# A recurrent-state copy on VectorE, moved ahead of the scaling of the next rows in the first chunk of each sequence

## The chip, the cores and the metric

The kernel runs on one core of one Trainium2 chip. The metric is the device time of one execution in microseconds. The names of the engines in the profile are PE (TensorE matmuls), PEld (TensorE weight loads), DVE (VectorE), ACT (ScalarE), POOL (GpSimd) and SP (the engine that issues the DMAs).

## What is computed

A retention block is followed by a feed-forward block whose weights and activations are quantized. There are 16 sequences of 512 rows with 512 columns.

```
x = x + retention(layernorm(x), ctx, ctx)      # 16 heads of 32, causal, decaying
x = x + ffn(layernorm(x))

retention: scores = (q @ k.T) * decay_mask ;  out = scores @ v     # q, k rotated (xpos)
ffn:       gate = silu(bitlinear(x, w_gate)) ;  up = bitlinear(x, w_up)
           bitlinear(gate * up, w_down)
bitlinear: rows quantized to 8 bits by 127 / max|row|, weights to -1, 0, 1
```

## The kernel before, in words

The 512 rows of a sequence are cut into four chunks of 128 rows, so that there are 64 tiles. Retention is computed chunk by chunk: inside a chunk by masked scores, and across chunks by a state of 32x32 per head (`st`). `state` (PE, line 861) multiplies the rotated keys of a chunk with its context rows into `st_ps`, a corner of the PSUM tile `gu_ps[:, 1]`. `update_state` (DVE) brings that to SBUF: in chunk 0 it copies it (line 570), in chunks 1 and 2 it adds it to the old state (line 572), in chunk 3 it does nothing. `attend_state` (PE, line 847) uses the state in chunks 1 to 3.

The work is a software pipeline written out by hand. Each engine has a queue of its own and goes through the same steps `s`. In step `s` the retention works on tile `n = s + 3`, while the feed-forward part works on tile `s` and the down projection on tile `s - 2`. Engines wait for each other on semaphores, and what stands in a queue behind a waiting instruction waits with it.

TensorE goes through a step in this order: first half of `gate` (line 903), `scores` (822), first half of `up` (915), second half of `gate`, `attend` (838 for the early queries, then 861, 869 and 847), second half of `up` (915), `transpose_attn` (894), `down` (929), and `transpose_qk` of the next tile (794 and 798). In chunk 0, `attend` puts the state product (861) ahead of the late queries (869), and there is no 847. In chunks 1 and 2 it is 869, 861, 847.

The second half of `up` writes over `st_ps`, since that is a part of the bank that it fills. So it waits for the state to be out of it:

```python
wait(pe, prod_done, t.times(2, half))
n = t + LAG
if half == 1 and n.exists() and n.chunk() < CH - 1:
    wait(pe, state_updated, n.states(n.chunk() + 1))
```

VectorE goes through a step in this order: layernorm statistics, `mask_scores` (560, two instructions), `product(s, 0)` (610, gate times up), `scale_x(n - 1)` (593, 595 and 598, three instructions that find the largest value of the rows of tile `n - 1` and from it the factor `aqs`), `update_state(n)` (570 or 572), `max_h(s, 0)` (616), `floor_h` (624), `product(s, 1)` (610), `max_h(s, 1)`, `scale_h` (631, 634, 636), `residual(n)` (577), `finish(s - 2)` (646), and small statistics. `scale_x` waits for ScalarE's `ln2_apply` (line 413), and its result `aqs` is used by ScalarE's `round_x` (418), which stands in ScalarE's queue behind `copy_attn` (399). `convert_x` (425) and a transposing DMA from the SP queue follow; the tile that they prepare is multiplied two steps later.

The first three tiles go through `early_step` instead, where other work (the rounding of the weights) is mixed in. It has its own call of `update_state`, and so the copy of tile 0 stands there.

Of the kernel before, what the change touches and what calls it, by code (L numbers as in the profile page):

```python
# [65 lines left out]
def wait(eng, sem, value):  # L66
    if value <= 0:
        return
    eng.wait_ge(sem, value)
# [8 lines left out]
def retention_bitffn_kernel(nc, x, ctx_in, w_gate_t, w_up_t, w_down_t, tables, causal, out):  # L78
# [4 lines left out]
    with ctx:  # L83
# [135 lines left out]
        def early(s):  # L219

            return s.k < 0
# [296 lines left out]
        def _(dve):  # L518
            v = nc.vector

            def ln1_stats(n):
                slot = n.k % 4
                wait(dve, x_loaded[slot], n.uses(4, 16) + 16)
                v.bn_stats(bn1[:, :], x_sb[:, slot, :]).then_inc(bn1_done, 1)

            def ln1_wait(n):
                wait(dve, bn1_done, n.times(1, 1))

            def ln1_aggregate(n):
                v.bn_aggr(mv1[:, n.k % 2, :], bn1[:, :]).then_inc(mv1_done, 1)  # L530
# [23 lines left out]
            def mask_scores(n, pair):  # L554

                if n.k == 0:
                    dve.wait_ge(causal_loaded, 16)
                wait(dve, attn_done, n.times(1, 0))
                wait(dve, scores_done, n.times(1, 1))
                v.tensor_tensor(sm[:, 2 * pair:2 * pair + 2, :], at_ps[:, 2 * pair:2 * pair + 2, :],  # L560
                                causal_sb[:, :, :], ALU.mult).then_inc(masked, 1)

            def update_state(n):
                c = n.chunk()
                if c == CH - 1:
                    return
                wait(dve, state_product, n.states(c + 1))
                wait(dve, attn_done, n.times(1, 0))
                if c == 0:
                    v.tensor_copy(st[:, 0, :], st_ps).then_inc(state_updated, 1)  # L570
                else:
                    v.tensor_tensor(st[:, c % 2, :], st_ps, st[:, (c - 1) % 2, :], ALU.add).then_inc(state_updated, 1)
# [6 lines left out]
            def ln2_stats(n):  # L579
                slot = n.k % 8  # L580
                wait(dve, x2_done, n.times(1, 1))
                v.bn_stats(bn2[:, :], x2[:, slot, :]).then_inc(bn2_done, 1)
# [7 lines left out]
            def scale_x(n):  # L590
                slot = n.k % 8
                wait(dve, xn2_done, n.times(1, 1))
                v.tensor_reduce(amax[:, :], xn2[:, :], AX.X, ALU.max, apply_absolute_value=True).then_inc(amax_done, 1)
                wait(dve, amax_done, n.times(1, 1))
                v.tensor_scalar(astep[:, slot:slot + 1], amax[:, :], 1.0 / QMAX, 1e-5 / QMAX,
                                ALU.mult, ALU.max).then_inc(astep_done, 1)
                wait(dve, astep_done, n.times(1, 1))
                v.reciprocal(aqs[:, n.k % 2:n.k % 2 + 1], astep[:, slot:slot + 1]).then_inc(aqs_done, 1)

            def scales(n):  # L600

                v.tensor_tensor(sgu[:, n.k % 4, :], wdq[:, GATE:UP + 1], astep[:, n.k % 8:n.k % 8 + 1].to_broadcast([P, 2]),
                                ALU.mult).then_inc(gu_scales, 1)

            def product(t, half):
                wait(dve, up_done, t.times(2, half + 1))
                wait(dve, silu_done, t.times(2, half + 1))
                if half == 0:
                    wait(dve, hq_done, t.times(1, -1))
                v.tensor_tensor(pr[:, t.k % 2, 1024 * half:1024 * (half + 1)], gu_ps[:, 1, :], gs[:, half, :],  # L610
                                ALU.mult).then_inc(prod_done, 1)

            def max_h(t, half):

                wait(dve, prod_done, t.times(2, half + 1))
                v.tensor_reduce(pmax[:, half:half + 1], pr[:, t.k % 2, 1024 * half:1024 * (half + 1)], AX.X, ALU.max,  # L616
                                apply_absolute_value=True).then_inc(pmax_done, 1)

            def floor_h(t):

                slot = t.k % 4
                wait(dve, gu_scales, t.times(1, 1))
                wait(dve, pmax_done, t.times(2, 1))
                v.tensor_scalar(hfloor[:, :], pmax[:, 0:1], sgu[:, slot, 1:2], 1e-5 / QMAX,
                                ALU.mult, ALU.max).then_inc(hfloor_done, 1)

            def scale_h(t):
                slot, b = t.k % 4, t.k % 2
                wait(dve, hfloor_done, t.times(1, 1))
                wait(dve, pmax_done, t.times(2, 2))  # L630
                v.tensor_scalar(hstep[:, :], pmax[:, 1:2], sgu[:, slot, 1:2], hfloor[:, :],
                                ALU.mult, ALU.max).then_inc(hstep_done, 1)
                wait(dve, hstep_done, t.times(1, 1))
                v.reciprocal(hinv[:, :], hstep[:, :]).then_inc(hinv_done, 1)
                wait(dve, hinv_done, t.times(1, 1))
                v.tensor_scalar(hqs[:, b:b + 1], hinv[:, :], sgu[:, slot, 1:2], QMAX, ALU.mult, ALU.mult).then_inc(hqs_done, 1)  # L636
# [59 lines left out]
            def early_step(s):  # L696
                n, m = s + LAG, preparing(s)
                ln1_apply(n + 1)
                if m is None:
                    rotate_first_q()  # L700
                else:
                    mask_scores(n, 1)
                    mask_scores(n, 0)
                    if m > 0:
                        for q in (2, 3):
                            narrow_weight(m - 1, q)
                            clip_weight(m - 1, q)
                    if m != DOWN:
                        scale_weight(m)
                if (n - 1).exists():  # L710
                    ln2_apply(n - 1)
                    scale_x(n - 1)
                    round_x(n - 1)
                if m == DOWN:
                    scale_weight(m)
                    round_last_part()
                    narrow_weight(m, WPARTS - 1)
                if n.exists():
                    update_state(n)
                ln1_stats(n + 2)  # L720
                ln1_wait(n + 2)
                ln1_aggregate(n + 2)
                if n.exists():
                    residual(n)
                    ln2_stats(n)
                    ln2_wait(n)
                    ln2_aggregate(n)
                if (s + 1).exists():
                    scales(s + 1)
                if m == DOWN:  # L730

                    for q in range(WPARTS - 1):
                        narrow_weight(m, q)
                elif m is not None:
                    for q in range(2):
                        narrow_weight(m, q)
                        clip_weight(m, q)

            def step(s):
                if early(s):  # L740
                    return early_step(s)
                n = s + LAG
                if (n + 2).exists():
                    ln1_stats(n + 2)
                    ln1_wait(n + 2)
                if (s + 1).exists():
                    scales(s + 1)
                if (n + 2).exists():
                    ln1_aggregate(n + 2)
                if n.exists():  # L750
                    mask_scores(n, 1)
                    mask_scores(n, 0)
                if s.exists():
                    product(s, 0)
                if (n - 1).exists():
                    scale_x(n - 1)
                if n.exists():
                    update_state(n)
                if s.exists():
                    max_h(s, 0)  # L760
                    floor_h(s)
                    product(s, 1)
                    max_h(s, 1)
                    scale_h(s)
                if n.exists():
                    residual(n)
                if (s - 2).exists():
                    finish(s - 2)
                if n.exists():
                    ln2_stats(n)  # L770
                    ln2_wait(n)
                if s.exists():
                    scale_y(s)
                if n.exists():
                    ln2_aggregate(n)
                if s.k == 0:
                    for q in range(WPARTS):
                        clip_weight(DOWN, q)
# [261 lines left out]
```

## Time and profile before

| what | value |
|---|---|
| three runs | 1018.01 us (median), 1016.2 to 1018.56 |
| profiled execution | 1015.3 us, its span 1013.5 us |
| mean granted TensorE clock | 0.997 of full speed |
| busy: PE / PEld / DVE | 923.0 / 529.2 / 817.6 us |
| busy: ACT / POOL | 677.5 / 625.1 us |
| length of a step, tiles 5 on | 14.3 us in chunks 0 and 3, 14.7 us in chunks 1 and 2 |

The span is the time from the first to the last instruction; the profiled execution's own time has 1.8 us around it. All times inside the trace are counted from the span's start. "Idle before" is the time that an engine stood still ahead of an instruction, with the one that released it. The ends of matmuls are modelled, and a few matmul records are missing from the trace: of the eight of a half of `up` the first is, as a rule.

### The profile page before, as it was taken

How to read it: one execution, taken by the hardware profiler on the slowest of the kernel's cores; microseconds unless marked ns; L12 is line 12 of the kernel's file. 1: busy time of each engine (PE TensorE's matmuls, PEld its weight loads, DVE VectorE, ACT ScalarE, POOL GpSimd, SP SyncE). 2: the span in 40 equal slices, each digit the busy share in tenths (PEclk: the TensorE clock that was granted, in tenths of full speed). 3: DMA queues.
4: the chain of work that ended last, by engine and by line, in shares of the span. 5: the costliest groups of instructions: out<-in, count | busy, mean ns of one | idle time of the engine just before them, and what ended most of it. 6: DMA issues, size and time to landing. Idle time of an engine off the chain costs nothing.

```text
span 1013.5 us, 35109 instructions
## 1 busy us (share of the span) xinstructions
PE 923.0 (91%) x14983; PEld 529.2 (52%) x15110; DVE 817.6 (81%) x1440; ACT 677.5 (67%) x670; POOL 625.1 (62%) x903
## 2 busy tenths in 40 slices
PE   2456999999999999999999999999999999999996
PEld 2333555555555555555555555555555555555542
DVE  4799888888888888788888888888888888888773
ACT  4796666766776677567657766776676667666753
POOL 3768667665766676567657656766676667666300
PEclk9999999999999999999999999999999999999999
DMA  9942354444444443444453355435543554454243
GB/s 346 381 114 53 80 117 90 91 110 109 95 93 111 113 90 93 113 95 90 107 113 90 90 115 106 97 88 116 96 104 92 116 95 102 94 117 64 60 83 83
DMA packets 211563, 111.86 MB, mean 110 GB/s; under 512 B 173392, under 2 KB 189776, under 8 KB 210384
## 3 DMA queue, kind: packets, MB, share of 16 engines
q1 hardware_dynamic: 211408, 109.61, 46.2%
q8 instruction: 119, 1.95, 0.8%
q14 instruction: 36, 0.29, 0.1%
HBM read 50.86 MB, written 16.78 MB: 67 GB/s over the span
## 4 chain that ended last, share of the span: by engine, by line
PE 86%; DVE 4%; issue 4%; DMA 2%; SPq 2%; POOL 1%; ACT 1%; DVEq 0%; POOLq 0%; ACTq 0%
PE gu_ps L903 21%; PE at_ps L929 21%; PE gu_ps L915 21%; PE at_ps L822 6%; PE at_ps L869 3%; PE at_ps L794 3%; PE at_ps L798 3%; PE at_ps L894 3%; PE at_ps L838 2%; PE at_ps L847 2%; DMA tab<-in_tables 2%; PE gu_ps L861 1%; SPq L257 1%; SPq L235 1%; DVE ffn L610 0%
## 5 line engine op out<-in xcount | busy, mean ns | idle before, releaser
L394 ACT ACTIVATE qkT<-at_ps 128x1024 f32<-128x1024 f32 x64 | 65.5, 1024 | 277.4 <-PE at_ps L798 277.4
L903 PE MATMUL gu_ps<-wgu,xqT 128*128 128x512 bf16 x1022 | 243.9, 382 | 2.9 <-ACT ffn L435 2.6
L915 PE MATMUL gu_ps<-wgu,xqT 128*128 128x512 bf16 x900 | 216.9, 381 | 26.0 <-issue 20.4
L929 PE MATMUL at_ps<-stage_up 128*128 128x512 bf16 x1023 | 231.4, 379 | 4.7 <-DMA stage_up<-ffn 3.7
L560 DVE TENSOR_TENSOR sm<-at_ps,causal_sb 128x1024 f32<-128x1024 f32 x128 | 150.7, 1219 | 67.6 <-PE at_ps L822 67.6
L610 DVE TENSOR_TENSOR ffn<-gu_ps,ffn 128x1024 f32<-128x1024 f32 x128 | 156.2, 1220 | 55.1 <-PE gu_ps L915 55.1
L337 POOL TENSOR_TENSOR ve<-mv,eps 128x1 f32<-128x1 f32 x64 | 15.3, 239 | 289.6 <-DVE mv L588 289.6
L903 PEld LDWEIGHTS gu_ps<-wgu,xqT 128*128 128x128 bf16 x1024 | 100.7, 98 | 111.6 <-ACT ffn L435 3.4
L929 PEld LDWEIGHTS at_ps<-stage_up 128*128 128x128 bf16 x1024 | 100.0, 98 | 112.7 <-DMA stage_up<-ffn 4.2
L616 DVE TENSOR_REDUCE pmax<-ffn 128x1 f32<-128x1024 f32 x128 | 155.3, 1214 | 2.3
L915 PEld LDWEIGHTS gu_ps<-wgu,xqT 128*128 128x128 bf16 x1024 | 90.8, 98 | 113.8 <-issue 18.5
L435 ACT ACTIVATE ffn<-gu_ps,sgu 128x1024 f32<-128x1024 f32 x128 | 141.2, 1103 | 4.7 <-PE gu_ps L903 3.3
L440 ACT ACTIVATE ffn<-ffn,hqs 128x2048 f32<-128x2048 f32 x64 | 127.6, 1994 | 15.2 <-DVE hqs L636 15.2
L447 ACT ACTIVATE ffn<-ffn 128x2048 bf16<-128x2048 f32 x64 | 121.6, 1901 | 0.0
L348 POOL TENSOR_TENSOR kr<-c_sb,tab 128x512 f32<-128x512 f32 x64 | 81.4, 1272 | 10.9 <-DMA tab<-in_tables 10.9
L352 POOL TENSOR_TENSOR kr<-kr,ktmp 128x512 f32<-128x512 f32 x64 | 82.4, 1288 | 5.0
L352 POOL TENSOR_TENSOR qr<-qr,qtmp 128x512 f32<-128x512 f32 x63 | 81.1, 1287 | 4.9
L348 POOL TENSOR_TENSOR qr<-xn,tab 128x512 f32<-128x512 f32 x63 | 82.8, 1315 | 0.0
L349 POOL TENSOR_TENSOR ktmp<-c_sb,tab 128x512 f32<-128x512 f32 x64 | 82.7, 1292 | 0.0
L349 POOL TENSOR_TENSOR qtmp<-xn,tab 128x512 f32<-128x512 f32 x63 | 81.2, 1289 | 0.0
L822 PEld LDWEIGHTS at_ps<-qkT 32*64 32x64 f32 x4096 | 63.5, 134 | 32.8 <-issue 27.6
L822 PE MATMUL at_ps<-qkT 32*64 32x128 f32 (+1 forms) x4096 | 72.6, 263 | 5.6 <-ACT qkT L394 3.5
(80 smaller groups left out, 1239.6 us busy)
## 6 DMA issues: line engine op xcount, KB each, us to landing
x_sb<-in_x SPq DMA_DIRECT2D x64, 256.0 KB, 2.7
out<-ffn SPq DMA_DIRECT2D x64, 256.0 KB, 2.5
c_sb<-in_ctx SPq DMA_DIRECT2D x64, 128.0 KB, 2.6
c_sb<-in_ctx SPq DMA_DIRECT2D x128, 64.0 KB, 2.4
tab<-in_tables SPq DMA_DIRECT2D x8, 512.0 KB, 10.4
ffn<-in_w_gate_t SPq DMA_DIRECT2D x4, 1024.0 KB, 11.0
stage_up<-in_w_up_t SPq DMA_DIRECT2D x4, 1024.0 KB, 15.4
ffn<-in_w_down_t SPq DMA_DIRECT2D x4, 1024.0 KB, 8.1
```

The costliest lines, as they stand in the source:

```text
L348: g.tensor_tensor(dst, src, tab[:, cos, c, :], ALU.mult).then_inc(products, 1)
L349: g.tensor_tensor(pairs(tmp), pairs(src)[:, :, ::-1], pairs(tab[:, sin, c, :]), ALU.mult).then_inc(products, 1)
L352: g.tensor_tensor(dst, dst, tmp, ALU.add).then_inc(rotated, 1)
L435: a.activation(gs[:, half, :], gu_ps[:, 0, :], ACT.Silu, scale=sgu[:, t.k % 4, 0:1]).then_inc(silu_done, 1)
L440: a.activation(pr[:, t.k % 2, :], pr[:, t.k % 2, :], ACT.Copy, scale=hqs[:, t.k % 2:t.k % 2 + 1], bias=MAGIC).then_inc(h_rounded, 1)
L560: v.tensor_tensor(sm[:, 2 * pair:2 * pair + 2, :], at_ps[:, 2 * pair:2 * pair + 2, :], causal_sb[:, :, :], ALU.mult).then_inc(masked, 1)
L610: v.tensor_tensor(pr[:, t.k % 2, 1024 * half:1024 * (half + 1)], gu_ps[:, 1, :], gs[:, half, :], ALU.mult).then_inc(prod_done, 1)
L616: v.tensor_reduce(pmax[:, half:half + 1], pr[:, t.k % 2, 1024 * half:1024 * (half + 1)], AX.X, ALU.max, apply_absolute_value=True).then_in ...
L822: last = mm(at_ps[rows, j, q], kT[r, P * g + rows.start:P * g + rows.stop], qT[r, q], start=True, stop=True)
L903: last = mm(gu_ps[:, 0, 512 * c:512 * (c + 1)], xqT[:, t.k % 4, k, :], wg[:, k, 1024 * half + 512 * c:1024 * half + 512 * (c + 1)], start= ...
L915: last = mm(gu_ps[:, 1, 512 * c:512 * (c + 1)], xqT[:, t.k % 4, k, :], wu[:, k, 1024 * half + 512 * c:1024 * half + 512 * (c + 1)], start= ...
L929: last = mm(dn_ps, hqT[:, t.k % 2, k, :], wd[:, k, :], start=(k == 0), stop=(k == KB - 1))
```

## The change

In the ordinary steps (tile 3 on), and there in chunk 0 alone, `update_state(n)` is called ahead of `scale_x(n - 1)`. In chunks 1 and 2 it stays behind it. The tiles concerned are 4, 8, ... 60, which makes 15 of the 64; tile 0 is in `early_step`, which does not change. No instruction is added or removed.

```diff
                 if s.exists():
                     product(s, 0)
+                if n.exists() and n.chunk() == 0:
+                    update_state(n)
                 if (n - 1).exists():
                     scale_x(n - 1)
-                if n.exists():
+                if n.exists() and n.chunk() > 0:
                     update_state(n)
                 if s.exists():
                     max_h(s, 0)
```

## Rows read from the trace of the kernel before

**Rows 1.** The page, part 4: the chain that ended last, by engine.

```profile
PE 86%; DVE 4%; issue 4%; DMA 2%; SPq 2%; POOL 1%; ACT 1%; DVEq 0%; POOLq 0%; ACTq 0%
```

**Rows 2.** Waits, whole run: us in total, times, longest us.

```profile
DVE st L572 <- PE gu_ps L861: 8.9, 29, 0.3
...
PE gu_ps L915 <- DVE st L570: 5.1, 15, 0.6
```

**Rows 3.** Timeline of VectorE, the step of tile 12 (chunk 0): start, us, line.

```profile
214.02 0.68 DVE L593 TENSOR_REDUCE amax<-xn 128x1 f32<-128x512 f32 x1
...
214.92 0.16 DVE L598 RECIPROCAL aqs<-astep 128x1 f32<-128x1 f32 x1
215.00 0.29 DVE L570 COPY st<-gu_ps 128x128 f32<-128x128 f32 x1
215.21 1.21 DVE L616 TENSOR_REDUCE pmax<-ffn 128x1 f32<-128x1024 f32 x1
...
217.36 1.23 DVE L610 TENSOR_TENSOR ffn<-gu_ps,ffn 128x1024 f32<-128x1024 f32 x1 [0.62 <-PE gu_ps L915]
...
224.96 2.36 DVE L560 TENSOR_TENSOR sm<-at_ps,causal_sb 128x1024 f32<-128x1024 f32 x2 [1.09 <-PE at_ps L822]
```

**Rows 4.** Timeline of TensorE's matmuls in that step.

```profile
214.38 0.46 PE L861 MATMUL gu_ps<-c_sb,kr 128*32 128x32 f32 x32
214.66 0.67 PE L869 MATMUL at_ps<-sm,c_sb 128*32 128x64 f32 x32
```

**Rows 5.** Timeline of TensorE's weight loads in that step.

```profile
215.41 1.42 PEld L915 LDWEIGHTS gu_ps<-wgu,xqT 128*128 128x128 bf16 x8 [0.24 <-issue]
```

**Rows 6.** Timeline of TensorE, then VectorE, in the next step (tile 13, chunk 1).

```profile
229.19 0.50 PE L861 MATMUL gu_ps<-c_sb,kr 128*32 128x32 f32 x32
...
229.73 0.29 DVE L572 TENSOR_TENSOR st<-gu_ps,st 128x128 f32<-128x128 f32 x1 [0.31 <-PE gu_ps L861]
```

**Rows 7.** Timeline of the step of tile 0 (early, chunk 0).

```profile
24.23 0.65 PE L861 MATMUL gu_ps<-c_sb,kr 128*32 128x32 f32 x32
...
24.95 0.29 DVE L570 COPY st<-gu_ps 128x128 f32<-128x128 f32 x1 [0.62 <-PE gu_ps L861]
```

**Rows 8.** Timeline of the step before (tile 11, chunk 3): matmuls, then weight loads.

```profile
200.62 0.54 PE L847 MATMUL at_ps<-qkT,st 32*32 32x128 f32 x32
...
201.08 1.41 PEld L915 LDWEIGHTS gu_ps<-wgu,xqT 128*128 128x128 bf16 x8 [0.20 <-issue]
```

**Rows 9.** Timeline of the step of tile 4 (the first chunk 0 that changes).

```profile
98.56 0.46 PE L861 MATMUL gu_ps<-c_sb,kr 128*32 128x32 f32 x32 [0.58 <-DVE ffn L610]
...
99.40 0.29 DVE L570 COPY st<-gu_ps 128x128 f32<-128x128 f32 x1
...
99.81 0.13 PEld L915 LDWEIGHTS gu_ps<-wgu,xqT 128*128 128x128 bf16 x2 [0.46 <-issue]
...
100.11 3.19 PE L915 MATMUL gu_ps<-wgu,xqT 128*128 128x512 bf16 x7 [0.60 <-DVE st L570]
...
103.34 1.23 DVE L610 TENSOR_TENSOR ffn<-gu_ps,ffn 128x1024 f32<-128x1024 f32 x1 [2.20 <-PE gu_ps L915]
```

**Rows 10.** Windows, tile 4: us, busy PE PEld DVE ACT POOL, granted clock, DMA.

```profile
99.50:100.00 0.50, 0.01 (x1) 0.13 (x2) 0.50 (x2) 0.41 (x1) 0.50 (x1) 0.98 1.13 204
100.00:100.50 0.50, 0.39 (x1) 0.15 (x1) 0.50 (x1) 0.50 (x2) 0.42 (x2) 0.50 0.37 72
...
103.25:103.50 0.25, 0.25 (x4) 0.25 (x3) 0.16 (x1) 0.00 (x0) 0.00 (x0) 0.72 0.66 71
```

**Rows 11.** Timeline of ScalarE, the step of tile 12.

```profile
216.35 0.72 ACT L418 ACTIVATE xn<-xn,aqs 128x512 f32<-128x512 f32 x1
...
222.19 1.02 ACT L394 ACTIVATE qkT<-at_ps 128x1024 f32<-128x1024 f32 x1 [4.46 <-PE at_ps L798]
```

**Rows 12.** Timeline of GpSimd, then TensorE: the queries rotated and read.

```profile
230.67 1.27 POOL L352 TENSOR_TENSOR qr<-qr,qtmp 128x512 f32<-128x512 f32 x1
...
235.78 0.60 PE L794 MATMUL at_ps<-ident,qr 128*128 128x128 f32 x4
```

## The prediction

> **What bounds the kernel now.** I read the chain that ended last first: PE makes up 86% of it, so a change counts as far as it lets TensorE start something earlier, or later [rows 1]. Then the waits, for those that touch the state copy. TensorE's second half of `up` waited 15 times for the copy of line 570, 5.1 us in all, the longest 0.6 us [rows 2]. These are just the 15 tiles that the change concerns. Without the longest, which is tile 4, 14 waits share 4.5 us, 0.32 us each; so tiles 8 to 60 behave alike, and one of them, tile 12, can stand for 14. That 0.32 us is not all to be had: it holds the time that TensorE needs to switch from `attend` to `up` anyway.
>
> So the timeline of tile 12. On VectorE `scale_x` is issued from 214.02 to 215.00, then the copy starts at 215.00 and the next instruction at 215.21 [rows 3]. On TensorE the state product that the copy needs ends at 214.38 + 0.46 = 214.84 [rows 4], 0.16 us ahead of the copy. The copy is late because `scale_x` is in front of it. It ends at 215.29, and the first weight load of `up` starts at 215.41, 0.12 us behind that [rows 3, 5].
>
> **The change, term by term.** It adds and removes no instruction; it swaps a copy (0.21 us from start to start) with `scale_x` (0.98 us) on VectorE [rows 3]. Neither issues a DMA, and no semaphore is added.
>
> *The copy itself.* At 214.02 VectorE now comes to the copy and stands still until the product releases it. How long after the product's end that is, no row of these 14 steps shows, as the copy never waited there. Two rows bound it. In the next step the same product ends at 229.19 + 0.50 = 229.69, and the waiting VectorE starts at 229.73, 0.04 us later [rows 6]; 29 such waits are in the trace [rows 2]. In the early step of tile 0, with the product in the same place as in a changed step, it is 24.95 - 24.88 = 0.07 us [rows 7]. I take 0.04, from the steady part, and keep 0.07. The copy then starts at 214.88 and not at 215.00: 0.12 us earlier, with 0.09 as the other end.
>
> *What TensorE can use of it.* The late queries (869) end at 214.66 + 0.67 = 215.33 [rows 4]. In chunk 3, where `up` waits for no copy, its weight load starts at 201.08, and the matmuls ahead of it end at 200.62 + 0.54 = 201.16 [rows 8]: the load comes 0.08 us before the modelled end. The same here would be 215.25, against 215.41 now, so 0.16 us is the most that an earlier copy can give. 0.12 lies below that and passes in full. The 14 steps give 14 x 0.12 = 1.68 us (at 0.09: 1.26 us).
>
> *Tile 4.* Here TensorE waits for `product`, and the state product runs from 98.56 to 99.02, while the copy starts only at 99.40 [rows 9]. Released at 99.06, it would gain 0.34 us (with 0.07: 0.31). VectorE's next use of that `up` waits 2.20 us for TensorE [rows 9], so it follows. Gain 0.34 us.
>
> *What it costs VectorE.* `scale_x` starts at 214.88 + 0.21 = 215.09 and no more at 214.02, and `max_h` starts at 216.07, 0.86 us later than now. The cover is two waits. Ahead of the second `product` VectorE stood idle for 0.62 us, so it was ready at 217.36 - 0.62 = 216.74; it is ready at 217.60 now, 0.24 us later than it starts today [rows 3]. This shift runs on through `residual`, `finish` and the statistics, to the mask of the next step, ahead of which VectorE idles 1.09 us for the scores [rows 3]. There 0.24, and the 0.12 by which TensorE is earlier, leave 0.73 us. I cost it at nothing; if that cover were gone, each step would lengthen by 0.24 us or more.
>
> *Who waits for `scale_x`.* ScalarE's `round_x` starts at 216.35, behind `copy_attn` in its queue [rows 11]. The factor was there at 214.92 + 0.16 = 215.08 [rows 3], and will be at 216.15 or so: 0.2 us to spare. Were it late, ScalarE would still idle 4.46 us before its next copy [rows 11], and the transposing DMA behind it on the SP queue serves a tile two steps away. Cost nothing. Behind `residual` GpSimd's norm and rotation come 0.24 us later; the rotated queries end at 230.67 + 1.27 = 231.94, and TensorE reads them at 235.78 [rows 12]. Cost nothing. What is late next at `up` is TensorE itself, 0.04 us behind the copy.
>
> **Sum:** 1.68 + 0.34 = 2.02 us less, from 1.57 us (0.07 throughout) up. The profiled execution, 1015.3 us, would take 1013.3; it is 2.7 us below the median of the three runs, 1018.01, and I set the difference against that median: 1018.0 - 2.0 = **1016.0 us**. The three runs lie between 1016.2 and 1018.56 of their own accord, so a median may come out about 1 us off. 0.2%, about what a measurement of this kernel can tell from no change, is 2.04 us: the sum lies just at that bound.
>
> A page bears on the weakest term. The ends of matmuls here are modelled, so the product may in truth end later than 214.84, and the rows place the release at 0.04 to 0.07 us behind that end [rows 6, 7]. The Trainium skill, Perfetto Trace Analysis, section "Tensor Engine Instruction (MATMUL, LD_WEIGHTS)", says that the profiler computes this end, and that the semaphore follows only when PSUM has acknowledged the bytes. By it the gain would be smaller by however much that takes beyond the modelled end; no row of before shows it for these 14 steps.
>
> **Rivals.**
> *The copy is not released earlier (chance 0.13).* In the changed steps the product is issued faster (the next group starts 214.66 - 214.38 = 0.28 us behind it) than in chunk 1, and its modelled end may flatter it [rows 4]. If the real end is near today's start of the copy, the 14 steps gain 0 to 0.5 us, and tile 4 some 0.3: 1017.2 to 1017.7 us. For it: 0.12 us is no more than the spread of such delays. Against: tile 0, with the same order, shows 0.07 [rows 7].
>
> *The clock of the first changed step (0.17).* In tile 4 the granted clock is 0.98 until about 100.0 and then at 0.50, the lower level of 1.2 GHz, until between 103.25 and 103.5 [rows 10], after TensorE had waited for the mask and for `product`. Nearly the whole of this `up` runs in it: it starts at 99.81 and VectorE gets it at 103.34 [rows 9]. If the slow stretch stays where it is while `up` moves ahead by 0.34 us, that much of it runs at twice the clock, and up to 0.34 us more are gained. If the earlier `up` does away with the stretch, the seven matmuls shown at 3.19 us need half of that, but VectorE then sets the end: it was ready for that `up` at 103.34 - 2.20 = 101.14, and will be 99.06 + 0.21 + 0.98 - (99.40 + 0.21) = 0.64 us later, at 101.78, so that tile 4 gains 1.56 us at most [rows 3, 9]. Total gain 2.4 to 3.2 us: 1014.8 to 1015.6 us. For it: the load of `up` stands just ahead of the fall. Against: what TensorE did before that does not change.
>
> *VectorE's wait takes the place of TensorE's (0.06), slower.* VectorE now stands idle for 214.88 - 214.02 = 0.86 us a step, with work behind it. Place: the second `product` and all that follows. It decides from the point where VectorE reaches the next mask more than 1.09 us late [rows 3]. Then `attend`, which needs the mask, starts later. If none of that slack is there in truth, the 0.24 us count in 14 steps: 3.4 us more, 1021.4 us. Against: the 1.09 us is four times what is needed, and line 570's steps all look alike.
>
> That the change does nothing at all would need a program that is in the same order; the diff reorders 15 of 64 tiles, so I give that no chance of its own.
>
> **How the numbers follow.** The forecast, a gain of 1.57 to 2.02 us, has 0.60; the rivals 0.13, 0.17 and 0.06; 0.04 for what I don't see. With the scatter of medians the forecast is measured as faster by over 0.2% in two cases of five (0.24) and otherwise within it (0.35, with 0.01 slower). The first rival adds 0.12 to "same" and 0.01 to "slower", the second 0.16 to "faster" and 0.01 to "same", the third 0.06 to "slower"; the rest is shared. Faster 0.41, same 0.50, slower 0.09. The range takes in the two rivals next to the forecast and 0.4 us or so of the scatter at the top: 1014.2 to 1018.4; the third lies outside.
>
> **What would show it right or wrong.** In the profile after: the copy of line 570 ahead of line 593, released by line 861, with an idle time of some 0.8 us; TensorE's wait for line 570 at 14 x 0.20 us in place of 0.32; the mask's idle time at 0.7 in chunk 0; no wait of line 418 for line 598; steps of chunk 0 shorter by 0.12. If the copy starts less than 0.09 us earlier, the release was mis-sized; if the step is not shorter though the copy is earlier, TensorE's own switch was; if the mask waits for nothing, the cover was.

## The result, and the profile after

The changed kernel takes 1014.34 us (median of 14 runs, 1013.23 to 1016.36), the kernel before 1017.25 us (14 runs, 1015.54 to 1018.85). The ratio is 0.9975, with a 95% interval from 0.9967 to 0.9983: some 2.5 us less (1.7 to 3.4). The time lies in the forecast range of 1014.2 to 1018.4 us, near its lower end; the forecast was 1016.0. A second measurement (e4 below) gave 0.9984 [0.9972, 0.9996], 1.6 us less. How much of the 2.5 us is the change has therefore to be read from the traces, step by step.

The profiled execution took 1014.2 us, its span 1012.4. Lines behind the edit have moved by two (861 is 863, 869 is 871, 915 is 917, and so on). The waits of the whole run, as in [rows 2] (us in total, times, longest):

```profile
DVE ffn L610 <- PE gu_ps L917: 44.4, 51, 2.5
...
DVE st L570 <- PE gu_ps L863: 12.6, 16, 0.8
...
DVE st L572 <- PE gu_ps L863: 9.0, 29, 0.3
...
ACT xn L418 <- DVE aqs L598: 0.2, 1, 0.2
```

The first of these lines was, before:

```profile
DVE ffn L610 <- PE gu_ps L915: 55.1, 66, 2.5
```

VectorE now waits in front of the copy, 0.81 us in each of the 14 steps and 0.6 us in tiles 0 and 4. Its waits for the matmuls of `up` ahead of line 610 fall from 66 to 51: those of the 14 steps are gone, and one of tile 3, where nothing changed; the one of tile 4 is still there, with 1.23 us in place of 2.20. TensorE's wait for line 570 is gone from the list. That shows little, as it is missing in the list of e1 too, where 14 of the 15 steps are as before: in the trace of before the record of the first matmul of this `up` is missing ([rows 5] have a load at 215.41, and the first matmul shown starts at 215.66), which made the wait look like 0.32 us. What TensorE does is seen better in its weight loads. The timeline of VectorE in the step of tile 12, which answers to [rows 3]:

```profile
214.15 0.29 DVE L570 COPY st<-gu_ps 128x128 f32<-128x128 f32 x1 [0.81 <-PE gu_ps L863]
214.36 0.68 DVE L593 TENSOR_REDUCE amax<-xn 128x1 f32<-128x512 f32 x1
...
215.26 0.16 DVE L598 RECIPROCAL aqs<-astep 128x1 f32<-128x1 f32 x1
215.34 1.20 DVE L616 TENSOR_REDUCE pmax<-ffn 128x1 f32<-128x1024 f32 x1
...
216.78 1.21 DVE L610 TENSOR_TENSOR ffn<-gu_ps,ffn 128x1024 f32<-128x1024 f32 x1
...
224.11 2.35 DVE L560 TENSOR_TENSOR sm<-at_ps,causal_sb 128x1024 f32<-128x1024 f32 x2 [0.97 <-PE at_ps L824]
```

TensorE's matmuls and the first weight load of `up` in that step ([rows 4, 5]):

```profile
213.61 0.46 PE L863 MATMUL gu_ps<-c_sb,kr 128*32 128x32 f32 x32
213.89 0.67 PE L871 MATMUL at_ps<-sm,c_sb 128*32 128x64 f32 x32
214.59 1.89 PE L917 MATMUL gu_ps<-wgu,xqT 128*128 128x512 bf16 x8
```

```profile
214.56 1.42 PEld L917 LDWEIGHTS gu_ps<-wgu,xqT 128*128 128x128 bf16 x8 [0.16 <-issue]
```

Three distances matter. The state product ends at 213.61 + 0.46 = 214.07 and the copy starts at 214.15: 0.08 us, where it was 0.16 us before. The copy ends at 214.44 and the weight load comes 0.12 us behind it, as before. So TensorE still starts `up` when the copy lets it, only earlier. The second `product` waits for nothing, and the next mask still waits 0.97 us.

**Where the time went.** I measured each step from the start of its first `product` to that of the next step, in both traces. From tile 8 to tile 60 the step of a chunk 0 falls from 14.33-14.34 to 14.25-14.26 us, every time; all other steps from tile 5 on keep their length to 0.01 us but for three (below). From the first `product` of the first tile to that of the last the kernel before takes 991.38 - 82.20 = 909.18 us, the changed one 988.87 - 82.15 = 906.72, so 2.46 us less:

| where | us less |
|---|---|
| 14 steps of chunk 0, tiles 8 to 60, 0.08 each | 1.1 |
| step of tile 4 | 0.31 |
| step of tile 3, ahead of the first changed instruction | 0.34 |
| tiles 25, 26, 33 (1.00, -0.24, -0.03): TensorE stops inside a line | 0.73 |

The last two are not the change, and that of tile 4 may be the change only in part (see e1 and e2). Of a stop this is one, in the kernel before, timeline of TensorE in the step of tile 25:

```profile
405.22 0.43 PE L847 MATMUL at_ps<-qkT,st 32*32 32x128 f32 x11 [0.70 <-issue]
```

TensorE stands still in the middle of 32 matmuls of one line, with nothing that the profile shows to wait for. Nearly every trace here has such stops at the same few tiles, and which of them it has and how long they are differs from one to the next. Behind the last `product` the changed kernel then loses 1.4 us. Its last down projection, and that of the kernel before:

```profile
1004.00 5.04 PE L931 MATMUL at_ps<-stage_up 128*128 128x512 bf16 x16 [3.66 <-DMA stage_up<-ffn]
```

```profile
1006.51 3.63 PE L929 MATMUL at_ps<-stage_up 128*128 128x512 bf16 x15 [3.67 <-DMA stage_up<-ffn]
```

The same work behind the same wait took 5.04 us in one and 3.63 us in the other. Windows of the changed kernel there, then of the kernel before (us, busy times, granted clock, DMA):

```profile
1004.00:1007.00 3.00, 3.00 (x8) 1.07 (x9) 0.00 (x0) 0.00 (x0) 0.00 (x0) 0.52 0.00 1
```

```profile
1006.50:1009.00 2.50, 2.48 (x12) 1.19 (x13) 0.00 (x0) 0.00 (x0) 0.00 (x0) 1.00 0.00 1
```

The clock was near its lower level of 1.2 GHz in one and at 2.4 GHz in the other. So the two spans differ by only 1.1 us, while the change accounts for 1.1 us, or 1.1 + 0.31 = 1.4 us with tile 4. A single trace is decided by such things as much as by the change, and the steps are what can be compared.

### The profile page after: what moved, and what is told of

Read it like the earlier page. It is cut to its first block, busy times and chain, and to the rows that moved or that the text cites. A ratio compares the mean times of both kernels' runs of the same rounds, so it can differ in the third digit from the quotient of the medians.

```text
span 1012.4 us, 35236 instructions
## 1 busy us (share of the span) xinstructions
PE 944.6 (93%) x15110; PEld 529.0 (52%) x15110; DVE 816.2 (81%) x1440; ACT 677.7 (67%) x670; POOL 625.4 (62%) x903
## 4 chain that ended last, share of the span: by engine, by line
PE 88%; DVE 4%; DMA 2%; SPq 2%; issue 1%; POOL 1%; ACT 1%; DVEq 0%; POOLq 0%; ACTq 0%
PE gu_ps L917 23%; PE at_ps L931 21%; PE gu_ps L905 21%; PE at_ps L824 6%; PE at_ps L871 3%; PE at_ps L796 3%; PE at_ps L800 3%; PE at_ps L896 3%; PE at_ps L840 2%; PE at_ps L849 2%; DMA tab<-in_tables 2%; PE gu_ps L863 2%; DVE sm L560 1%; SPq L257 1%; SPq L235 0%
## 5 line engine op out<-in xcount | busy, mean ns | idle before, releaser
L917 PE MATMUL gu_ps<-wgu,xqT 128*128 128x512 bf16 x1024 | 244.5, 381 | 2.6 <-issue 0.8
L905 PE MATMUL gu_ps<-wgu,xqT 128*128 128x512 bf16 x1024 | 242.3, 379 | 2.6 <-ACT ffn L435 2.6
```

The costliest lines, as they stand in the source:

```text
L905: last = mm(gu_ps[:, 0, 512 * c:512 * (c + 1)], xqT[:, t.k % 4, k, :], wg[:, k, 1024 * half + 512 * c:1024 * half + 512 * (c + 1)], start= ...
L917: last = mm(gu_ps[:, 1, 512 * c:512 * (c + 1)], xqT[:, t.k % 4, k, :], wu[:, k, 1024 * half + 512 * c:1024 * half + 512 * (c + 1)], start= ...
```

## The experiments

The theory is: TensorE starts the second half of `up` earlier by as much as the copy does, and nothing else counts. Its rivals are a gain that sits in the first changed step (clock), a cost or gain through VectorE's own time, and more in the steps than the order of two instructions. All steady steps in one table, in us from `product` to `product`, with the ratio of the times to the kernel before:

| kernel | chunk 0 | chunk 1 | chunk 2 | chunk 3 | ratio |
|---|---|---|---|---|---|
| before | 14.34 | 14.73 | 14.73 | 14.35 | |
| changed | 14.26 | 14.73 | 14.73 | 14.35 | 0.9975 [0.9967, 0.9983] |
| e1, tile 4 alone | 14.34 | 14.73 | 14.73 | 14.35 | 1.0000 [0.9991, 1.0009] |
| e2, from tile 8 | 14.26 | 14.73 | 14.73 | 14.35 | 0.9980 [0.9970, 0.9989] |
| e3, inside the scaling | 14.26 | 14.73 | 14.73 | 14.35 | 0.9986 [0.9976, 0.9995] |
| e4, changed again | 14.26 | 14.73 | 14.73 | 14.35 | 0.9984 [0.9972, 0.9996] |
| e5, other bank | 14.18 | 14.63 | 14.63 | 14.35 | 0.9957 [0.9941, 0.9973] |
| e6, other bank + change | 14.18 | 14.63 | 14.63 | 14.35 | 0.9953 [0.9935, 0.9971] |
| e7, one reduction more | 14.26 | 14.73 | 14.73 | 14.35 | 0.9989 [0.9977, 1.0001] |
| e8, two more | 14.35 | 14.63 | 14.73 | 14.35 | 0.9991 [0.9980, 1.0002] |
| e9, four more | 15.54 | 14.39 | 14.73 | 14.35 | 1.0136 [1.0120, 1.0151] |
| e10, state first everywhere | 14.26 | 14.65 | 14.65 | 14.35 | 0.9948 [0.9935, 0.9960] |

**e1 and e2: the two halves of the change.**

```diff
-                if n.exists() and n.chunk() == 0:
+                if n.exists() and n.k == 4:
...
-                if n.exists() and n.chunk() > 0:
+                if n.exists() and n.k != 4:
```

(e1, against the changed kernel.) e2 is the reverse: chunk 0 without tile 4.

> The copy stands ahead of the scaling in tile 4 alone, the other 14 chunk-0 steps are as before. Theory (the gain is the earlier start of the second half of up, nothing else): 0.3 us less than before, ratio 0.9997; the copy of tile 4 starts 0.07 us after the end of the state product, the 14 others 0.16 us after it. Rival (most of the measured 2.5 us comes from the first changed step, through the clock of its up): 1 us or more less.

> The copy stands ahead of the scaling in tiles 8 to 60, tile 4 is as before. Theory: 14 x 0.08 = 1.1 us less than before, ratio 0.9989, each of the 14 steps 0.08 us shorter. Rival (the early step carries it): nothing beyond 0.5 us. Second rival (there is more in these steps than the order of two instructions, for instance fewer stops of TensorE inside line 847): 2 us or more less.

e1 measures no difference; its interval (0.9 us to both sides) holds the 0.3 us of the theory and shuts out its rival, a gain of 1 us or more in tile 4. e2 shows the 14 steps at 14.26 us. Timed it gains 2.0 us (1.1 to 3.0), where the steps give 1.1. Its first rival, nothing beyond 0.5 us, falls; the theory's number is at the edge, so the second rival of e2 is not shut out by the times, but no step of its trace is shorter than the theory has it.

e1 also shows what the clock can do in tile 4. Timeline of VectorE, and a window with the granted clock (us, busy times of the engines, clock, DMA):

```profile
99.09 0.29 DVE L570 COPY st<-gu_ps 128x128 f32<-128x128 f32 x1 [0.59 <-PE gu_ps L863]
101.72 1.22 DVE L610 TENSOR_TENSOR ffn<-gu_ps,ffn 128x1024 f32<-128x1024 f32 x1
```

```profile
100.00:104.00 4.00, 4.00 (x26) 2.56 (x25) 3.81 (x6) 2.57 (x4) 2.37 (x6) 1.00 0.47 107
```

Here the clock stayed at its upper level of 2.4 GHz, `up` was over before VectorE was ready, and the step of tile 4 took 12.41 us against 14.04 before. In the profiles of the changed kernel, e2 and e4 the slow stretch was there, a little earlier or later. In e2, where tile 4 is unchanged, its step took 13.74 us, as short as in the changed kernel's 13.73. So the length of that step is no measure of the change. The distance inside is: the copy starts 0.08 us behind the state product in e1 and in the changed kernel, against 0.38 us in [rows 9]. The changed kernel, TensorE and VectorE in the step of tile 4 (98.63 and 98.70 by these rounded times):

```profile
98.17 0.46 PE L863 MATMUL gu_ps<-c_sb,kr 128*32 128x32 f32 x32 [0.58 <-DVE ffn L610]
...
98.70 0.29 DVE L570 COPY st<-gu_ps 128x128 f32<-128x128 f32 x1 [0.59 <-PE gu_ps L863]
```

**e3: VectorE gets its work back.**

```diff
+                if between is not None:
+                    update_state(between)
                 wait(dve, amax_done, n.times(1, 1))
```

(in `scale_x`, behind the reduction; chunk 0 passes the tile.)

> The copy stands behind the first of the three instructions of the scaling, and ahead of the other two, in chunk 0. VectorE then has work for 0.7 of the 0.8 us that it stands idle ahead of the copy. Theory: the copy is released at the same time as in the changed kernel, TensorE gains the same 0.08 us a step, and the time VectorE saves is worth nothing: the time of the changed kernel, 1.4 us or so less than before, with VectorE again waiting for TensorE ahead of the second product. Rival (VectorE's standing idle costs part of the gain): less time than the changed kernel, by up to 14 x 0.2 = 2.8 us.

VectorE now waits 0.22 us for the product instead of 0.81, and 0.37 us for `up` again:

```profile
214.76 0.46 PE L864 MATMUL gu_ps<-c_sb,kr 128*32 128x32 f32 x32
...
215.30 0.29 DVE L570 COPY st<-gu_ps 128x128 f32<-128x128 f32 x1 [0.22 <-PE gu_ps L864]
...
217.66 1.23 DVE L612 TENSOR_TENSOR ffn<-gu_ps,ffn 128x1024 f32<-128x1024 f32 x1 [0.37 <-PE gu_ps L918]
```

The copy still starts 0.08 us behind the product's modelled end (214.76 + 0.46 = 215.22). The steps are those of the changed kernel, 14.26 us, and the time is not below it. By the steps VectorE's idle time costs nothing, and this rival falls.

**e4: the change once more.**

> The changed kernel once more, for a second measurement beside the same runs of before as the other three. Theory: 1.4 us less by its trace (14 steps of 0.08 us and 0.3 us), ratio 0.9986, so that a part of the 2.5 us was scatter. Rival: 2.5 us again, ratio 0.9975, with a source that the single traces do not show.

The steps are the same to 0.01 us; the time came out 1.6 us below before (0.4 to 2.9), and the theory's 1.4 us fits. The first interval ends at 1.7 us, just short of it. What of the 2.5 us goes beyond 1.4 was not found in any step, and I take it for scatter without having shown it. The other runs miss their steps to both sides: e5 (below) gained about 1 us less than its steps give, e10 more.

**e5 and e6: no wait for the copy at all.** A half of `up` fills two parts of 512 columns of its PSUM tile, four matmuls each, and only the part with `st_ps` has to wait. The expectations call these parts banks; `st_ps` moves from the first to the second.

```diff
-        st_ps = gu_ps[:, 1, 0:P]
+        st_ps = gu_ps[:, 1, 512:512 + P]
...
-                if half == 1 and n.exists() and n.chunk() < CH - 1:
-                    wait(pe, state_updated, n.states(n.chunk() + 1))
                 for c in range(2):
+                    if c == 1 and half == 1 and n.exists() and n.chunk() < CH - 1:
+                        wait(pe, state_updated, n.states(n.chunk() + 1))
```

> The kernel before, with the state product in the other bank of its PSUM tile, so that the first four matmuls of the second half of up need not wait for the copy, and the wait stands ahead of the last four. Theory: TensorE loses no time to the copy in any chunk; chunk 0 steps get 0.16 us shorter, steps of chunks 1 and 2 about 0.10 us, tile 4 about 0.4: 14 x 0.16 + 0.4 + 29 x 0.10 = 5.5 us less than before, ratio 0.9946. Rival (the switch of TensorE from attend to up takes what it takes, and the copy hid in it): less than 2 us.

> The same bank move with the change on top. Theory: with nothing on TensorE waiting for the copy its place on VectorE is worth nothing: the time of the bank move alone, within 0.5 us. Rival (the change gains through VectorE or ScalarE): 1 us or more less than the bank move alone; rival (VectorE's wait costs): 1 us or more above it.

TensorE in the step of a chunk 0 of e5, where the late queries are followed by `up` with nothing between:

```profile
215.31 0.68 PE L869 MATMUL at_ps<-sm,c_sb 128*32 128x64 f32 x32
215.92 1.90 PE L915 MATMUL gu_ps<-wgu,xqT 128*128 128x512 bf16 x8
```

`up` starts 0.61 us behind the start of the late queries; in the changed kernel it is 0.70. Chunk 0 becomes 0.16 us shorter than before, and chunks 1 and 2 by 0.10, to the number expected. Timed it is 4.4 us less than before (2.7 to 6.0), with the 5.5 of the expectation inside. With the wait gone, the change on top adds nothing: all steps are equal. So in the steady steps the whole effect runs through this one wait. The bank move alone beats both kernels.

**e7, e8 and e9: how much VectorE can be late.** The reductions go to places that nobody reads.

```diff
+                if n.exists() and n.chunk() == 0 and s.exists():
+                    for i in range(2):
+                        v.tensor_reduce(amax2[...], x2[:, (n.k - 1) % 8, :], AX.X, ALU.max, ...)
```

(1, 2 and 4 of them, behind `scale_x`.)

> The changed kernel with one more reduction of 128x512 on VectorE behind the scaling in each chunk-0 step (0.71 us, its result is not used). Theory: VectorE has 0.97 us of idle time ahead of the next mask, so it costs nothing: the time of the changed kernel, the mask's idle time falling to about 0.3 us. Rival (VectorE already sets the end of these steps): 15 x 0.7 = 10 us more.

> The same with two such reductions (1.42 us, not used). Theory: they exceed the idle time by 0.3 to 0.45 us, so each of 15 steps gets that much longer: 4.5 to 7 us more than the changed kernel, and the mask of the next step waits for nothing. Rival (the cover is longer than the idle time of one step, since later steps have idle time too): the mask comes late but TensorE does not, no change.

> The changed kernel with four reductions of 128x512 behind the scaling in each chunk-0 step (their results are not used; two of them took 1.18 us from start to start, so four take 2.36). Theory, after two cost nothing (the mask came 0.13 us late, yet attend was ready for it only 0.9 us after its end): the next mask comes 1.18 us later still and ends at the time of attend plus some 0.25 us, and the product behind it ends 0.6 us after TensorE wants to start the state product: the step behind each of 14 gets 0.3 to 0.6 us longer, 4 to 9 us more than the changed kernel. Rival (VectorE has still more cover): no change against the changed kernel.

One costs nothing, as expected: the steps keep their length, and the mask's idle time falls to 0.38 us. Two cost nothing either, against the theory: the mask of the next step no longer waits, but TensorE keeps its time. The times alone could not show this: both intervals, 2.3 and 2.0 us less than before to 0.1 and 0.2 more, hold the changed kernel and the kernel before alike; but they shut out the 4.5 to 10 us of the two expectations. VectorE, then TensorE in e8:

```profile
224.71 2.32 DVE L561 TENSOR_TENSOR sm<-at_ps,causal_sb 128x1024 f32<-128x1024 f32 x2
```

```profile
223.37 1.10 PE L828 MATMUL at_ps<-qkT 32*64 32x128 f32 x64
...
227.96 0.46 PE L844 MATMUL at_ps<-sm,c_sb 64*32 64x64 f32 x32
```

The mask ends at 227.03 and `attend` starts at 227.96, behind `gate`, so even a late mask has 0.9 us to spare. (14.35 and 14.63 us in the table add up to the 28.99 of 14.26 and 14.73: the late `product` only moves the mark between two steps.) With four, the cost came at once and at another place. The waits of e9, and TensorE in the step behind a chunk 0:

```profile
PE at_ps L828 <- DVE ffn L647: 12.4, 14, 0.9
```

```profile
227.13 1.09 PE L828 MATMUL at_ps<-qkT 32*64 32x128 f32 x64 [0.88 <-DVE ffn L647]
```

`scores` waits for `finish` (646 before, 647 here), which reads a part of `at_ps` that `scores` writes over. 14 waits of 0.88 us, steps of 15.54 + 14.39 = 29.93 us against 28.99: 0.94 us each, 13 us in all, and timed 1.36% more than before. My expectation had 0.3 to 0.6 us and the wrong wait.

**e10: the state product first in every chunk, and the state ahead of the scaling everywhere.**

```diff
-                if n.chunk() == 0:
-                    state(n)
-                    last = attend_late_queries(n)
-                else:
-                    attend_late_queries(n)
-                    state(n)
+                state(n)
+                last = attend_late_queries(n)
+                if n.chunk() > 0:
                     last = attend_state(n)
```

(On VectorE `update_state(n)` stands ahead of `scale_x(n - 1)` in every chunk.)

> State product ahead of the late queries in chunks 1 and 2 as well, and the copy or sum ahead of the scaling there too. Theory on the release: the delay from the product's modelled end to VectorE's start goes with the order on TensorE, so it is 0.07 to 0.08 us in chunks 1 and 2 now and not 0.04. Theory on the time: in chunks 1 and 2 the sum is done long before up wants its place, and those steps fall from 14.73 to 14.63 us as with the bank move, chunk 0 stays at 14.26: 28 x 0.10 = 2.8 us less than the changed kernel, 3.9 less than before. Rival on the release (it belongs to the copy instruction, or to chunk 0): 0.04 us there.

TensorE, then VectorE, in a chunk 1:

```profile
228.50 0.46 PE L861 MATMUL gu_ps<-c_sb,kr 128*32 128x32 f32 x32
```

```profile
229.04 0.29 DVE L572 TENSOR_TENSOR st<-gu_ps,st 128x128 f32<-128x128 f32 x1 [0.81 <-PE gu_ps L861]
```

The product ends at 228.96 and VectorE starts at 229.04: 0.08 us, where [rows 6] had 0.04 in the same chunk with the same instruction. So it is in all 30 such waits of this trace, 0.08 us, while all 29 of the kernel before have 0.04 us. VectorE's own wait grew too, from 0.31 to 0.81 us; that this makes the difference is shut out by e3, where VectorE waited only 0.22 us in a chunk 0 and the delay was 0.08. The delay goes with the order on TensorE.

Yet the order moves the modelled end and not the release. Counted from the start of the state product, VectorE starts 229.73 - 229.19 = 0.54 us later in [rows 6], 229.04 - 228.50 = 0.54 here, and 214.15 - 213.61 = 0.54 in the changed kernel; wherever VectorE waited for it in the steps from tile 4 on it is 0.535 to 0.539 us. The product lasts 0.50 us by the profile when it stands behind the late queries and 0.46 ahead of them, as the last of its 32 matmuls starts 0.30 us behind the first in one order and 0.26 in the other, and what is counted from that end grows by the same 0.04 us. This does not hold for a slower product: that of tile 0 lasts 0.65 us, and the copy starts 0.72 us behind its start [rows 7].

The steps of chunks 1 and 2 fall to 14.65 us, not quite 14.63. Timed it gains 5.3 us (4.1 to 6.6) where the theory had 3.9, just outside the interval; by the steps it is 14 x 0.08 + 28 x 0.08 + 0.3 = 3.7. What the time has beyond that is not found in a step of this kind.

## Why the prediction was right, and which step missed

- **The bound and the part that counts** were right: TensorE's start of the second half of `up`, 15 tiles, 14 of them alike. e5 and e6 show that the change acts on the steady steps through nothing else. The 0.32 us of waiting in each was too much, as a missing record had stretched it, but it was used only as a bound; for the same reason the sign "14 x 0.20 us in place of 0.32" cannot be read.
- **The copy's release missed.** I took 0.04 us between the product's modelled end and VectorE's start, from the 29 waits of chunks 1 and 2, and kept 0.07 from tile 0. It is 0.08, some 0.01 us beyond the farther end. So the copy is 0.08 us earlier and not 0.12, below the 0.09 that I had named as the sign of a mis-sized release, and the 14 steps give 1.1 us, not 1.68; even the low end of 1.26 was too high. The step that failed is the carrying over of a delay counted from a modelled end to a product whose modelled end lies elsewhere. Tile 0, with the same order on TensorE, came closer; and [rows 6], counted from the product's start, give 214.38 + 0.54 = 214.92 for the copy, which is the 0.08 us that came. The Trainium skill, Perfetto Trace Analysis, section "Tensor Engine Instruction (MATMUL, LD_WEIGHTS)", says that this end is computed and that the semaphore follows the acknowledged write. The trace agrees: VectorE starts 0.04 us behind the modelled end in one order and 0.08 in the other, and 0.54 us behind the product's start in both.
- **The first rival** (the copy is not released earlier) named this mechanism, that the faster issue may flatter the modelled end. It did, by 0.04 us, where the rival's gain of at most 0.5 us needed 0.08 or more.
- **What TensorE can use** was right: the cap of 0.16 us a step is just what e5 gained in chunk 0, and the 0.12 us from copy to weight load did not change.
- **Tile 4** was right in kind: the copy is released 0.31 us earlier behind its product, the value of the 0.07 end, against 0.34 taken. The clock rival was right that it can happen: one execution of e1 ran this `up` at the upper clock, and VectorE's `product` came at 101.72, where 101.78 had been worked out. But e2, with tile 4 unchanged, had as short a step as the changed kernel; what the clock does there is not shown to come from the change.
- **VectorE's lateness at no cost** was right, and e3 and e7 confirm it. Its size was not: the mask was to keep 0.73 us of its wait and keeps 0.97. The cover was three waits and not two: `finish` had stood waiting for `down`, and that wait took up 0.12 us of the delay (last section).
- **The slower rival** had the wrong place. It was to decide when the mask comes more than 1.09 us late. e8 took that wait away without cost; e9 shows that `finish` ahead of `scores` decides first, after some 1.5 us (2.36 us added, 0.88 waited).
- **`round_x`** has no wait for the factor in the 14 steps, as said. In tile 4, which the prediction did not look at for this, it now waits 0.2 us (the line 418 of the list above), with no loss that the trace shows. In the ordinary steps TensorE waits for GpSimd's rotation only ahead of tile 4, before the first changed instruction.
- **The total.** The forecast was 2.0 us less and the measurement 2.5 (1.7 to 3.4), then 1.6 (0.4 to 2.9) in e4. "Within 0.2%" was given 0.50 and "faster" 0.41, and 0.25% was measured, so the likelier of the two did not come. By the steps the change is worth 1.1 us, 1.4 with tile 4. The nearness of 2.0 to the measured gain is thus partly luck, an overpriced term beside scatter in the same direction. The time came out 1.7 us below 1016.0, 0.8 us of that because the kernel before also measured lower, 1017.25 against 1018.01.

## What to carry to other kernels

When two instructions change places for the sake of a release, price the release by a row in which the releasing engine has the same neighbours in its queue, even if there is just one such row; and where the end of the releasing instructions is modelled, count from their start as well. Work that comes later on an engine is paid for where the first consumer of its later results runs out of slack, and that is not always its own next wait: follow each result behind it to its reader. And where a copy only holds up the reuse of its place, moving the place (here to the other bank) takes away the whole wait, which reordering only shortens.

## What the hardware did that I had not expected

- VectorE, when it was late, seemed to run the same chain faster than when it was on time. From `residual` (577) to `finish` (646, in e3 648) it took 0.72 us in e3, where the second `product` had waited, and 0.60 us in the changed kernel, where it had not. TensorE's `down`, then VectorE, in e3 and in the changed kernel:

```profile
217.89 3.62 PE L932 MATMUL at_ps<-stage_up 128*128 128x512 bf16 x16
...
220.88 0.68 DVE L577 TENSOR_TENSOR x<-at_ps,x_sb 128x512 f32<-128x512 f32 x1
221.60 0.75 DVE L648 SCALAR_TENSOR_TENSOR ffn<-at_ps,so,x 128x512 f32<-128x512 f32 x1
```

```profile
216.75 3.62 PE L931 MATMUL at_ps<-stage_up 128*128 128x512 bf16 x16
...
219.99 0.68 DVE L577 TENSOR_TENSOR x<-at_ps,x_sb 128x512 f32<-128x512 f32 x1
220.59 0.74 DVE L646 SCALAR_TENSOR_TENSOR ffn<-at_ps,so,x 128x512 f32<-128x512 f32 x1
```

  It is a wait that the profile does not mark. `finish` needs `down`, which ends by the profile at 217.89 + 3.62 = 221.51 in e3, 0.09 us ahead of `finish`; VectorE's idle time of 0.04 us carries no releaser. In the steady steps of the kernel before it is 0.09 us as well, to 0.001 us. In the changed kernel `down` ends at 220.37, 0.22 us ahead of `finish`, which then follows `residual` without a wait. So VectorE did not run faster; a short wait was gone.
- TensorE stops for 0.2 to 1.6 us a step in the same few tiles of most traces (25 and 26, 33 and 34, and 61 or 62), without a releaser; in e5 and e6 some of these stops stood at tiles 53 and 54 instead. The cause stays open. With the clock's slow stretches at tile 4 and at the tail they are enough to move single executions by a microsecond or two, as much as the change.
